# Two transformer layers on eight cores: the order of the maxima and of the loads in layer 1's projections

### What is the reference?

```python
q = (x @ w_q).reshape(B, S, 16, 64).transpose(0, 2, 1, 3)
k = (x @ w_k).reshape(B, S, 4, 64).transpose(0, 2, 1, 3)
v = (x @ w_v).reshape(B, S, 4, 64).transpose(0, 2, 1, 3)
q = _apply_rope(q)      # t1*cos - t2*sin, t1*sin + t2*cos
k = _apply_rope(k)
scores = jnp.einsum('bhqd,bhkd->bhqk', q, repeat(k)) * scale
attn = jax.nn.softmax(scores, axis=-1)
out = einsum(attn, repeat(v)) @ w_o
```

### Which lines change?

On VectorE `longest(s - 4)`, the maximum of the norms of block s-4, is put ahead of `rotate(s)` instead of behind it. On SyncE's queue the tables and the small matrices are sent for only after all three weights have landed.

```diff
 def sp_r(sp, K):
     B = K.r
+    for i in range(3):
+        sp.wait_ge(B.s_w[i], 16 * NC)
     tab = B.tab[:].rearrange("p (w k c) -> p w k c", k=3, c=512)
     for k, nm in enumerate(("cos4", "sin4", "cos4")):
         sp.dma_start(out=tab[:, :, k, :],
@@
     for s in range(R_STEPS):
+        if 0 <= s - 4 < R_NB:
+            longest(s - 4)
         if s < R_NB:
             rotate(s)
-        if 0 <= s - 4 < R_NB:
-            longest(s - 4)
```

### What did one profiled run look like?

How to read it: one execution, slowest core, us unless ns; L and a number is a source line. 1 busy time by engine, 2 the same in 40 slices (tenths; PEclk the granted TensorE clock), 3 DMA queues, 4 the chain that set the end, 5 groups by cost and what they waited for, 6 DMA issues and landing times.

```text
span 5241.4 us, 78892 instructions; the slowest of 8 cores (5223.2 to 5241.4 us)
## 1 busy us (share of the span) xinstructions
PE 4310.0 (82%) x28068; PEld 1439.1 (27%) x28068; DVE 1665.6 (32%) x2192; ACT 3972.0 (76%) x3302; POOL 230.3 (4%) x282
## 2 busy tenths in 40 slices
PE   6777777878697999969977668888888888888888
PEld 3311111111132333334443222222222222222223
DVE  5631212121346333387733331121111111111113
ACT  4689999999623999652222239999999999999990
POOL 0120000000000000030011110000000000000001
PEclk9866555555598999999989889999999999999999
DMA  4130000000113000174340010000000000000007
GB/s 118 33 49 1 1 1 1 1 1 1 53 55 93 16 17 32 53 238 108 110 138 29 29 28 5 6 5 5 5 5 6 5 5 5 6 5 5 5 4 257
DMA packets 95296, 202.08 MB, mean 39 GB/s; under 512 B 12489, under 2 KB 49354, under 8 KB 93902
## 3 DMA queue, kind: packets, MB, share of 16 engines
q1 hardware_dynamic: 69870, 139.88, 8.3%
q0 software_dynamic: 25056, 57.16, 4.5%
HBM read 149.55 MB, written 71.04 MB: 42 GB/s over the span
## 4 chain that ended last, share of the span: by engine, by line
ACT 42%; PE 31%; issue 17%; DVE 6%; DMA 2%; POOL 1%; ACTq 1%; DVEq 0%; POOLq 0%; SPq 0%
ACT l_PT L1504 27%; ACT l0a_PT L534 14%; PE l0f_PS L935 4%; PE l0f_PAV L949 4%; PE l_PLH L1261 3%; PE f_PP L775 2%; PE fin_PO L1544 2%; PE g_PK L1602 2%; PE g_PV L1629 2%; PE g_PR L1615 2%; PE l0f_PSM L963 1%; PE l0a_PS L470 1%; PE l0a_PAV L489 1%; ACT l0q_sq L183 1%; PE l_PLH L1243 1%
## 5 line engine op out<-in xcount | busy, mean ns | idle before, releaser
L1504 ACT ACTIVATE l_PT<-l_PS,bound 128x2048 bf16<-128x2048 f32 x1365 | 1970.8, 1538 | 25.2 <-PE l_PS L1445 21.5
L534 ACT ACTIVATE l0a_PT<-l0a_PS,bound 128x1024 bf16<-128x1024 f32 (+4 forms) x768 | 1049.1, 1441 | 51.8 <-PE l0a_PS L470 42.3
L1445 PE MATMUL l_PS<-l_qw,l_kT 64*128 64x512 bf16 x4096 | 682.8, 381 | 270.2 <-ACT l_PT L1504 266.0
L1459 PE MATMUL l_PAV<-l_PT,l_V 128*64 128x512 bf16 x4096 | 707.2, 396 | 20.3 <-DVE l_pavc L1515 19.5
L1472 PE MATMUL l_PSM<-l_PT,l_ones 128*64 128x512 bf16 x4096 | 674.6, 380 | 8.1 <-DVE l_sums L1517 8.1
L470 PE MATMUL l0a_PS<-l0a_qT,l0a_kT 32*128 32x512 bf16 (+3 forms) x2304 | 412.7, 529 | 215.0 <-ACT l0a_PT L534 210.1
L1515 DVE COPY l_pavc<-l_PAV 128x512 f32<-128x512 f32 x64 | 44.3, 692 | 1645.5 <-PE l_PAV L1459 1645.5
L997 ACT ACTIVATE l0f_PT<-l0f_PS,bound 128x1536 bf16<-128x1536 f32 (+1 forms) x330 | 475.5, 1501 | 56.5 <-PE l0f_PS L935 55.0
L1445 PEld LDWEIGHTS l_PS<-l_qw,l_kT 64*128 64x128 bf16 x4096 | 164.3, 93 | 851.4 <-issue 851.2
L489 PE MATMUL l0a_PAV<-l0a_PT,l0a_V 128*32 128x512 bf16 (+3 forms) x2304 | 315.2, 538 | 20.0 <-DVE l0a_PT L557 18.3
L557 DVE TENSOR_TENSOR l0a_PT<-l0a_PT,l0a_tri 128x256 bf16<-128x256 bf16 x256 | 65.9, 289 | 818.4 <-ACT l0a_PT L534 814.8
(11 more groups left out here) (228 smaller groups left out, 4119.5 us busy)
## 6 DMA issues: line engine op xcount, KB each, us to landing
l0q_x<-x SPq DMA_DIRECT2D x32, 512.0 KB, 3.8
tail_x<-x SPq DMA_DIRECT2D x32, 512.0 KB, 5.3
x<-tail_x SPq DMA_DIRECT2D x32, 512.0 KB, 3.6
g_x<-x SPq DMA_DIRECT2D x32, 512.0 KB, 5.5
a<-g_x POOLq DMA_DIRECT2D x32, 512.0 KB, 4.0
fin_x<-a SPq DMA_DIRECT2D x32, 512.0 KB, 5.7
out<-fin_x POOLq DMA_DIRECT2D x32, 512.0 KB, 5.6
kT0f<-f_slk SPq DMA_DIRECT2D x64, 128.0 KB, 1.8
```

The lines of the kernel that those rows point to most:

```text
L534: a.activation(cols(B.PT[k % 6], cnt, lead), cols(B.PS[k % 2], cnt, lead), AF.Exp, bias=K.a0.cb[:], scale=1.0).then_inc(B.s_exp, 1)
L1445: ins = pe.matmul(B.PS[k % 2][:, o:o + 512], A.kT[v][64 * ii:64 * ii + 64, 128 * kt:128 * kt + 128], B.qw[n % 2][64 * ii:64 * ii + 64, :], ...
L1459: ins = pe.matmul(B.PAV[64 * ii:64 * ii + 64, :], A.V[:, 256 * kt + 64 * gr:256 * kt + 64 * gr + 64], pt[:, o:o + 512], start=(kt == 0), s ...
L1504: a.activation(B.PT[k % 6][:, 0:1024 * cnt], B.PS[k % 2][:, 0:1024 * cnt], AF.Exp, bias=K.a1.cb[:], scale=0.125).then_inc(B.s_exp, 1)
```

### How fast was the old version?

| | |
|---|---|
| time, median of 3 runs | 5244.4 us (5242.63 to 5247.14) |
| time of the profiled execution | 5242.88 us |
| its span on the slowest core | 5241.4 us (cores: 5223.2 to 5241.4) |
| busy, share of the span | PE 82%, ACT 76%, DVE 32%, POOL 4% |
| chain of waits, largest shares | ACT 42%, PE 31%, issue 17%, DVE 6% |
| L1243, the values | 2731.24 to 2762 us of the span |
| first and last projection matmul of the 40 blocks (L1261) | 2762.7 and 3096.9 us |
| tables, 2,048 KB each, three of them: issue to landing | 24.9 to 27.6 us |
| weights `l_wq` and `l_wk`: issue to landing | 22.0 and 29.4 us |
| L1362, L1365, L1370, L1375 on VectorE, one block | 1.23, 1.22, 0.68, 0.68 us |

### Faster or slower?

The kernel now needs 2.9% less time.

| | before | after |
|---|---|---|
| ratio of the times, with its 95% interval | 1 | 0.9711 (0.9691 to 0.9731) |
| time worked out from it | 5244.4 us | about 5093 us, 151.6 us less (141 to 162) |
| granted clock over the blocks (windows below, core 5 before, core 3 after) | 0.88 | 1.00 |
| TensorE's wait for the maxima, first projection to the end | 109.8 us, 37 waits | 0.9 us, one wait, at the last block |
| TensorE's wait for the value weights, over the cores | 24.6 to 29.3 us | 16.6 to 18.6 us |

The profiled execution of the kernel after took 5222.85 us, its span 5221.3 us. In some executions of every kernel here, this one included, the granted clock of some cores is lower whatever the program, so times are compared between executions without that, and the stage after is read from the six cores that kept 1.00 in it (cores 0 and 1 had 0.81).

What follows compares the result with a forecast made beforehand. TensorE was taken to bound layer 1's projections, through its wait for VectorE's maximum in each block. From 5244.4 us, 149 us off for wait and slow matmuls, 2 added for loads, some 3 for unseen waits: about 5100 us, from 5080 to 5124.

Steps and rivals of the forecast that it cites:

- The wait in the loop: Layer 1's projections: TensorE's 3.01 us wait per block for VectorE's maximum goes, as the maximum runs while TensorE projects.
- The size of the wait: Layer 1's projections, ahead of the norm matmuls: the wait that goes is 105.8 us in the stretch shown.
- VectorE as the next limit: Layer 1's projections after the change: VectorE needs 3.8 us of each 4.75 us step and doesn't become the limit.
- 3 us for waits that it didn't see: Allowance added to the forecast time: some 3 us for waits not seen in the rows.
- The loads: Start of layer 1's projections: value weights sooner, tables later; 6 us gained to 10 lost, 2 us lost as the middle.
- The strongest case against the forecast: TensorE at half clock over the whole stretch: 40 steps of 9.5 us instead of about 8.4, about 5290 us; slower 0.02.
- the slow matmuls: Layer 1's 40 projection blocks: 181 us shown against 138 us without waits, so 43 us lost, expected back at full clock.

### Why was the prediction right?

The forecast was 5100 us, and the ratio gives about 5093. The main cause is a wait in the loop between TensorE and VectorE, and one run shows it: with the maximum put ahead of the rotation and nothing else changed, the kernel took 5088.1 and 5090.8 us where the kernel before took 5241.9 to 5284.9 us. Before, TensorE stood 3.01 us in each step at the norms, for a maximum whose input had long been ready (for 6.5 us in the first such step on core 5), but which stood on VectorE's queue behind a rotation that itself waited for TensorE's projection.

**The wait in the loop.** The forecast said that the wait goes, because the maximum is now done while TensorE projects. Of 109.8 us, 0.9 are left, at the last block, and projections start 4.75 us apart, as forecast from the one early step of the kernel before whose norms had no such wait. A second buffer for the norms, with VectorE's old order, gave the same 4.75 us steps and 5089.8 us: the tie through the one buffer is what cost time. The Trainium skill ("Perfetto Trace Analysis", section "Optimization Strategy") says that a gap that repeats on the engine that should be saturated can mean too few buffers; this trace agrees, with 3.01 us in each step and none with the second buffer.

**The size of the wait.** It was put at 106 us, from rows that held 35 of the 36 waits of 3.01 us. A step whose wait is filled with needless matmuls lasts 7.93 us and one without the wait 4.75 us, so 36 steps give 36 x 3.18 us, 114 us. This term was 8 us too small: one step was not in the rows, and each gave 0.17 us more than its wait.

**VectorE as the next limit.** The forecast gave it 3.8 us of each 4.75 us step. After the change TensorE is busy for 175 of 175 us and VectorE for 131, and VectorE waits 1.20 us per step for TensorE. The forecast also added 3 us for waits that it didn't see; one was there, at the third projection, 1.2 to 3.9 us over six cores, and it came of the loads.

**The loads.** Here the sign was wrong, at a small size: 2 us lost were forecast, as the middle of 10 lost to 6 gained, and about 4 were gained. With the loads reordered alone the stage takes 416.1 us instead of 420.4. The value weights came about 10 us sooner, as forecast. The tables were sent for 22 us later, on the cores read (32.6 us after the last FFN matmul instead of 10.3), and the forecast gave them 25 us to land, as they had taken before. That was the step that failed: sent for after the weights they landed in 14.5 and 14.7 us, where beside the weights they had taken 24.9 to 27.6 us. So the first rotation, which also waits for the small matrices behind them, could start 54.6 to 57.2 us after the last FFN matmul, over six cores, while before it started only at 59.0 to 64.5 us, held by the projection. In the total time 4 us can't be told from the spread of the runs.

**The strongest case against the forecast** was a halved clock over the whole stretch. It was 1.00 instead, as in layer 1's FFN, where TensorE was busy all the time too.

### What carries over to other kernels?

A wait that names an instruction of another engine may in truth be for what stands before it on that engine: here the maximum ran only behind a rotation, though its own input had been there for 6.5 us in the step read. So look at what stands before the instruction that was waited for, and whether its own input had long been there. Work that feeds a loop back goes ahead of work that waits for that loop, or the loop gets a second buffer; either alone was enough here. Count the slow matmuls behind short waits of TensorE as part of the waits' price. Work that price out from like numbers: busy time against busy time, and not a sum of busy times against a sum of distances between starts.

### What did the runs show of the hardware?

More work made the kernel faster: 507 needless matmuls of 128x512, 13 for each block but the first, raised the granted clock from 0.88 to 1.00 and took 33 us off the stage. In 36 steps they stood in a wait of 3.01 us and brought 38 us; in the last three blocks there was no such wait, and they cost time. Without them, 22 of these 36 steps on core 5 had a slow start, and such a step took 1.69 us more than one without (9.62 against 7.93 us).

Loads that ran beside each other slowed each other: sent for together, the tables took 24.9 to 27.6 us from issue to landing and the query and key weights 22.0 and 29.4 us (core 5 of the kernel before); sent for one after the other, 13.9 to 14.3 us and 7.2 and 9.5 us (core 5 of the kernel after).

Sending for the weights ahead of the tables brought the first matmul only from 24.6 to 29.3 us down to 16.6 to 18.6 us after the FFN's last one. On the core shown the first weight was sent for 10.5 us after that matmul (2855.06 against 2844.6 us in the trace), so most of the wait that is left is not a matter of which transfer goes first.
